# Writing a step's key columns one quarter ahead, beside a stream of dispatches on GpSimd

## The diff under test

In steps 2 and 3 of the second group, GpSimd writes the key columns of the next quarter (in `loc` and `wx`) ahead of this quarter's split, and so ahead of its two dispatches; a quarter of these steps no longer writes its own. The first copies of step 2 are made in the last quarter of step 1. The dispatches are written in another form and are the same ones in the same quarters, two in each of sixteen.

```diff
+FIRST_SENT = (GROUPS * STEPS - 2) * UNITS
...
+            def ahead(p, t):
+
+                return p == 1 and isinstance(t, int) and t >= 2
+
+            def sent(i):
+
+                k = i - FIRST_SENT
+                return range(2 * k, min(2 * k + 2, HT * KTOP))
+
             def quarter(u, p, t, i):
                 ve, pf, _ = behind(u, p, t, CTX)
-                if entering(i):
+                if entering(i) and not ahead(p, t):
                     step_weights(u, p, t, i, entry(p, t))
+                after = (u + 1, t) if u < UNITS - 1 else (0, t + 1)
+                if ahead(p, after[1]) and after[1] < T:
+                    step_weights(after[0], p, after[1], i + 1, False)
                 if entering(i):
                     split_scores(u, i)
                 if ending(u, p, t, CTX):
                     row_targets(pf * UNITS + ve)
-                if p == 1 and isinstance(t, int) and t >= 2:
-                    for k in range(KTOP):
-                        dispatch(0, (t - 2) * UNITS + u, k)
+                if isinstance(i, int) and i >= FIRST_SENT:
+                    for one in sent(i):
+                        dispatch(0, one // KTOP, one % KTOP)
```

## What the kernel has to compute

```python
for t in range(4):
    xc = x_ctx * var_drop
    pl, pc = _lin(x_loc, w_pl, b_pl), _lin(xc, w_pc, b_pc)
    x_joint = concatenate([x_loc, xc, pl * pc], axis=-1)
    q = _lin(x_joint, w_q, b_q)
    k = _lin(x_joint, w_k, b_k) * _lin(cmd, w_pk, b_pk)[:, None, :]
    v = _lin(x_joint, w_v, b_v) * _lin(cmd, w_pv, b_pv)[:, None, :]
    # for each of 4 edge types: (q @ w1)[:, :, None] + (k @ w2)[:, None, :]
    prob = softmax(logits)
    x_ctx = _lin(concatenate([xc, prob @ v], axis=-1), w_mu, b_mu)
ents = _lin(concatenate([x_loc, x_ctx], axis=-1), w_cb, b_cb)
probs = softmax(ents @ gate_w.T)
topk_probs, topk_idx = top_k(probs, 2)
out = x + sum of topk_probs * expert(topk_idx)   # relu(x @ w1 + b1) @ w2 + b2
```

## Baseline

| | |
|---|---|
| measured time, median of 3 | 577.26 us |
| profiled execution | 578.18 us, span 576.3 us |
| TensorE busy | 464.4 us (81%) |
| VectorE busy | 358.0 us (62%) |
| ScalarE busy | 306.8 us (53%) |
| GpSimd busy | 224.6 us (39%) |
| chain that ended last | PE 69%, issue 9%, DVE 6%, DMA 5%, POOL 5% |
| 260 to 340 us, per 20 us | PE 14.57 to 15.76, DVE 11.68 to 12.79, POOL 9.69 to 10.95; granted clock 0.86 to 0.91 |
| 240 to 260 us | PE 19.44, DVE 18.93, POOL 5.08; granted clock 1.00 |

### One profiled run, no edit

How to read it: one execution, slowest core, us unless ns; L and a number is a source line. 1 busy time by engine, 2 the same in 40 slices (tenths; PEclk the granted TensorE clock), 3 DMA queues, 4 the chain that set the end, 5 groups by cost and what they waited for, 6 DMA issues and landing times.

```text
span 576.3 us, 12742 instructions
## 1 busy us (share of the span) xinstructions
PE 464.4 (81%) x3168; PEld 389.5 (68%) x3201; DVE 358.0 (62%) x1055; ACT 306.8 (53%) x1107; POOL 224.6 (39%) x547
## 2 busy tenths in 40 slices
PE   5377899999999998997777788779960799999920
PEld 4256677777778876775555466669960699999920
DVE  4359899999879998996665566364530133333327
ACT  1014567676765665664444345546640366666635
POOL 0323332322222222324555455017777545445420
PEclk9779999999999998998888999979995699999975
DMA  8910000002101100000000000162222232221049
GB/s 260 361 67 18 3 1 1 1 18 59 34 28 33 52 2 2 2 1 19 19 19 29 18 19 24 44 183 76 70 79 71 84 88 66 63 62 56 28 150 295
DMA packets 35115, 36.08 MB, mean 63 GB/s; under 512 B 5097, under 2 KB 31116, under 8 KB 34672
## 3 DMA queue, kind: packets, MB, share of 16 engines
q1 hardware_dynamic: 30080, 21.98, 13.3%
q0 software_dynamic: 4688, 9.23, 4.4%
q10 hardware_dynamic: 288, 4.19, 1.8%
HBM read 24.85 MB, written 11.64 MB: 63 GB/s over the span
## 4 chain that ended last, share of the span: by engine, by line
PE 69%; issue 9%; DVE 6%; DMA 5%; POOL 5%; ACT 2%; SPq 2%; DVEq 0%; POOLq 0%; ACTq 0%
PE ps L474 64%; PE ps L563 2%; POOL expert_inputs L869 2%; DMA rcb<-rcb_d 2%; DMA w2s<-expert_rows 2%; PE ps L672 1%; POOL expert_rows L908 1%; ACT pay L719 1%; PE ps L545 1%; PE ps L592 1%; POOL loc L853 1%; DMA ad<-adj 1%; DVE Kef L1330 1%; DVE sc L1201 1%; PE ps L546 1%
## 5 line engine op out<-in xcount | busy, mean ns | idle before, releaser
L719 ACT ACTIVATE eqn<-ps,b1s 128x128 f32<-128x128 f32 x288 | 82.6, 368 | 50.0 <-PE ps L474 49.1
L1201 DVE TENSOR_REDUCE sc<-ps 128x128 f32<-128x512 f32 x128 | 87.2, 681 | 12.9 <-PE ps L474 6.3
L908 POOL DMA_INDIRECT expert_rows<-eqn,wx x72 | 70.5, 979 | 56.7 <-DVE eqn L1313 44.3
L474 PE MATMUL ps<-wx,xc 128*128 128x136 f32 x256 | 54.4, 295 | 41.1 <-issue 22.9
L869 POOL DMA_INDIRECT expert_inputs<-pay,posi x64 | 65.6, 1025 | 46.3 <-DVE posi L1042 23.5
L1313 DVE TENSOR_TENSOR eqn<-ps,b2s 128x128 f32<-128x128 f32 x72 | 21.0, 292 | 99.6 <-PE ps L474 98.2
L474 PE MATMUL ps<-xt,eqn 128*128 128x128 f32 x576 | 81.3, 286 | 1.6 <-DVE eqn L1283 1.5
L474 PE MATMUL ps<-w2s,eqn 128*128 x576 | 78.2, 280 | 0.8 <-ACT eqn L719 0.7
L474 PEld LDWEIGHTS ps<-wx,xc 128*128 128x128 f32 x256 | 42.6, 195 | 50.1 <-issue 44.4
L882 POOL CAST parts<-vac 128x16 bf16<-128x16 f32 x64 | 12.6, 197 | 162.7 <-DVE vac L1219 162.7
L474 PEld LDWEIGHTS ps<-xt,eqn 128*128 128x128 f32 x576 | 72.7, 198 | 2.8 <-issue 1.9
(11 more groups left out here) (176 smaller groups left out, 900.3 us busy)
## 6 DMA issues: line engine op xcount, KB each, us to landing
wx<-expert_inputs SPq DMA_DIRECT2D x72, 64.5 KB, 1.8
xs<-xT SPq DMA_DIRECT2D x16, 128.0 KB, 2.7
mk<-mask SPq DMA_DIRECT2D x16, 128.0 KB, 3.5
ad<-adj SPq DMA_DIRECT2D x16, 128.0 KB, 3.0
w1s<-w ACTq DMA_DIRECT2D x1, 2048.0 KB, 11.5
w2s<-w ACTq DMA_DIRECT2D x1, 2048.0 KB, 16.7
w1s<-expert_rows SPq DMA_DIRECT2D x4, 512.0 KB, 4.9
w2s<-expert_rows SPq DMA_DIRECT2D x4, 512.0 KB, 8.2
```

Source lines behind the costliest of these rows:

```text
L474: return nc.tensor.matmul(o, l, r, start=start, stop=stop, **k)
L719: return nc.scalar.activation(o, i, f, **k)
L908: g.indirect_dma_start(y_d, bass.IndirectOffsetOnAxis(ap=xgi[ring(i, n)], axis=0), yb[ring(i, n)], None, bounds_check=KTOP * TOK - 1, oob_ ...
L1201: v.tensor_reduce(sc[v_ % 2][:, b, :], ps_s[b][:, :].rearrange("p (r j) -> p j r", r=TYPES), AX.X, ALU.max).then_inc(s_sm, 1)
```

## A guess before measuring

GpSimd's own work was to bound a quarter at about 4.4 us instead of 6.24; savings of 22 us (waits), 3 us (last three quarters) and 2 us (clock) gave 577.3 - 27 = 550.3 us, predicted as 550.5, range 544.5 to 558.

## On the chip

The kernel now needs 5.2% less time.

The changed kernel takes 548.1 us (median of 4 runs, 546.45 to 551.93) beside 578.67 us for the kernel before on the same chip: a ratio of 0.9476, 95% interval 0.9408 to 0.9543, or some 30 us less. The profiled execution was the longest of the four, 551.93 us, with a span of 550.1 us.

The account below looks back on a forecast made before the run.

Parts of the forecast that it names:

- the loop from split to split: Second group's last two steps: split, two dispatches, key columns, value product, value rows form a closed loop of 6.24 us a quarter.
- its columns written a quarter ago: After the change, TensorE's value product finds its key columns already written, with dispatches and key copies out of its path.
- The wait had no name: TensorE's 20.2 us in 19 waits without a releaser, 264 to 345 us, read as waits for the key columns.
- the step that failed: In quarters with dispatches, GpSimd's own work, 4.29 us, should become the limit at about 4.4 us.
- a gap for the handover: Allowance between GpSimd's key copies and the next split, taking its 4.29 us to about 4.4 us a quarter.
- the loop through TensorE and VectorE: The loop left after the change, 4.06 us in a quarter without dispatches, below GpSimd's expected 4.4 us.
- the removed waits: Twelve of fifteen quarters behind a dispatch save 6.24 - 4.4 = 1.84 us each, 22 us.
- TensorE's clock: In some quarters the clock had dropped after TensorE's waits, lengthening the period; getting that back gives another 2 us.
- Last three quarters, with the gate product: The last three quarters also do gate product and row targets; estimated saving 1 us each, 3 us.
- The gain was kept: Behind the changed region nothing changes, so the whole gain should last to the end: 577.3 - 27 = 550.3 us.
- The way to the other side: Split stays chained behind dispatches; 16 quarters each pay 0.4 us of copies atop 6.24: 583 us; chance of slower 0.02.

## Afterwards

### Why the prediction was right, and where its sizes were off

**The cause.** A quarter starts one unit of two sets; the time from one of GpSimd's splits of `vac` to the next is its length. The prediction said that two dispatches to the experts stood between a quarter's split and the copies of the next quarter's key columns, so that TensorE's value product waited for them and the loop from split to split took 6.24 us. That is shown. With the copies moved from behind the two dispatches to ahead of the split, the kernel takes 548.1 us instead of 578.67 and a quarter 4.06 us. With the copies right behind the split, still ahead of both dispatches, it takes 548.75 us; with the copies between the two dispatches, 563.24 us and 5.24 us a quarter. No dispatch and no copy is removed in any of these; what a quarter pays is the dispatches that stand ahead of the copies. The prediction had the value product find its columns written a quarter ago; in the changed kernel they are ready 2.0 us, half a quarter, ahead, and 1.0 us is enough. The Trainium skill, page GPSIMD Engine Reference, section 4, says that a DMA issued through GpSimd has its descriptors generated by GpSimd's own cores; the traces agree in that a dispatch holds GpSimd for 1.0 us (between 0.97 and 1.17 as a rule) and a copy behind it starts only as it ends.

**The wait had no name.** The profile put TensorE's wait of 1.94 us a quarter down to "issue", that is to nothing. The prediction read the releaser from the times: the product began 0.11 us after the end of the copy. With one dispatch ahead of the copy the wait shrank to 0.94 us and again ended 0.10 us after it, so the reading was right.

**What limits a quarter now: the step that failed.** The prediction held that GpSimd's own work would become the limit, at 4.4 us a quarter: 4.29 us from the split to the end of the copies, and a gap for the handover. Measured are (310.86 - 290.59) / 5 = 4.05 us in the five most even quarters and (315.15 - 265.40) / 12 = 4.15 us over the first twelve; the eight quarters without a dispatch just ahead of them took 33.02 / 8 = 4.13 us in the same execution.

The size was too high. The second dispatch, 1.17 us in the quarter that was read, takes 0.98 us in the even quarters, and the next split starts 0.08 us before the copy ahead of it is reported to end, where a gap of 0.1 us had been added.

That GpSimd would be full came true: its work fills the quarter, with no pause before the split. But it is not the limit alone, since TensorE needs the same 4.05 us:

- With the copies right behind the split, GpSimd had 0.12 us to spare and TensorE was busy for 16.20 of 16.20 us; a quarter took 4.05 us.
- With one dispatch a quarter instead of two, GpSimd idled for 0.8 us ahead of the split, TensorE was busy throughout, and two quarters still took 4.11 and 4.05 us.
- With three dispatches a quarter took 5.32 us, and TensorE's transposes waited 1.25 us for the split. Less one dispatch and its gap (0.98 + 0.30 us), GpSimd's own work with two is 4.04 us.

So two dispatches are about the most that a quarter hides. The prediction had the loop through TensorE and VectorE at 4.06 us, and this value is the one that the quarter came down to.

**The sum.** Term by term, from the starts of the splits in the two traces:

- First twelve quarters with a dispatch ahead of them: 337.42 - 259.55 = 77.87 us before, 49.75 us after, 28.1 us saved. The prediction had 22 us for the removed waits and 2 us for TensorE's clock, 24 in all.
- Of these 28.1 us, 12 x (6.24 - 4.15) = 25.1 us are the shorter loop (22 predicted), and 77.87 - 12 x 6.24 = 3.0 us are quarters that were longer than 6.24 us before (2 predicted, for the clock). The clock is 2.1 us of the 3.0: in four quarters it took 2.74, 2.41, 2.23 and 2.53 us from the end of the copies to the next split instead of 1.94, with TensorE granted 0.50 to 0.64 of its clock (the windows below). The other 0.9 us lie on GpSimd, in two key copies of 0.85 and 0.78 us above all.
- Last three quarters, with the gate product: 356.02 - 337.42 = 18.60 us before and 330.66 - 315.15 = 15.51 us after, 3.1 us saved. The estimate was 3 us.
- Behind the last split: 576.3 - 356.02 = 220.3 us before and 550.1 - 330.66 = 219.4 us after. The gain was kept, as forecast.

```profile
265.20:266.78 1.58, 1.58 (x8) 0.82 (x7) 0.58 (x2) 0.00 (x0) 0.00 (x0) 0.50 0.00 0
277.40:279.74 2.34, 2.31 (x11) 1.57 (x12) 0.44 (x1) 0.12 (x2) 0.00 (x1) 0.62 0.08 28
291.10:293.02 1.92, 1.92 (x11) 1.16 (x11) 0.50 (x2) 0.00 (x0) 0.00 (x0) 0.64 0.05 17
329.00:331.20 2.20, 2.20 (x11) 1.44 (x11) 0.44 (x1) 0.00 (x0) 0.00 (x0) 0.54 0.03 8
```

(Kernel before: window, its length, busy time of TensorE, weight loads, VectorE, ScalarE and GpSimd with counts, granted clock, DMA share, GB/s.)

That is 31.2 us in the stretch, against 27 predicted; the missing 4 us are the limit put too high (3 us) and the longer copies and dispatches on GpSimd (1 us), while the clock's 2 us were right. The two profiled spans differ by 26.2 us only, since the execution of the changed kernel reached the stretch 5.9 us later (259.55 and 265.40 us); the medians, 30 us apart, agree with the stretch. The time fell at 548.1 us, 2.4 us below the 550.5 forecast and well inside its range.

**The way to the other side.** It was that the split would stay chained behind the dispatches and the early copies would add 0.4 us a quarter, for 583 us. The split does follow the dispatches and the copies on GpSimd, but its input arrives only shortly before: in one quarter `vac` was written from 301.99 to 302.42 and the split began at 302.75. The weight load of TensorE's transposes waited 0.36 us for the parts in that quarter, and the loop stayed at 4.06 us. This way becomes real with one dispatch more: with three in a quarter the transposes waited 1.25 us for the split, and the quarter took 5.32 us.

**The clock.** Before, with a wait of about 2 us in each quarter, TensorE was granted a mean of 0.86 or 0.87 in five of six pairs of quarters, part of the time at 1.2 GHz instead of 2.4. It cost time where the slow part fell between the end of the copies and the split: one quarter with a mean of 0.76 took 6.05 us and was none of the long ones. In the changed kernel, busy almost all the time, it had 1.00 throughout. The Trainium skill, page TensorE: Matmul & The Clock Gate, section "What's actually happening", says that the clock gate is set by how busy the array has been recently; the traces agree in direction. With the copies between the dispatches, and waits of 0.94 us, it was 1.00 as well.

### What to carry to other kernels

On an engine that works in order, put what another engine waits for ahead of slow work that nobody waits for: with two copies of 0.2 us each behind two dispatches a quarter took 2 us longer than with them ahead, 30 us in all. A wait that the profile puts down to no releaser can be read from the times: look for what ends about 0.1 us before it does. When a wait is taken away, look for the new limit among all the loops, not just in the engine that caused the old one: here the loop through TensorE, known from quarters without dispatches (4.06 us), was as long as GpSimd's own work, and emptying GpSimd further won nothing.

### What was not expected of the hardware

- With the copies between the two dispatches, the first key copy took 0.65 to 0.78 us in ten of the first twelve quarters, where it takes about 0.2 us in most quarters with the copies behind both dispatches or ahead of both. With it, taking the second dispatch out of the loop gave 1.0 us instead of about 1.5. Every key copy of 0.3 us or more, there and in the kernel before, ended 0.04 to 0.06 us after the same VectorE instruction (SCALAR_TENSOR_TENSOR, `pr<-sc`): in one quarter the copy ran from 305.95 to 306.60 us and that instruction from 306.15 to 306.56. So the copy seems to be held until VectorE is through; that was not tried.
- The same dispatch of 128 rows holds GpSimd for 0.97 to 1.02 us in most places, but for 1.16 or 1.17 us in others, and for 1.24 to 1.57 us in a few; in the kernel before it was often the second of a quarter that was long (320.94, 1.17 us), and in the changed kernel it took 0.98 us in the even quarters (301.51). What it collides with is open.
